# Attention scores on the full array, with zero-padded query copies made by POOL

**Trace summary.** How to read it: one execution, slowest core, us unless ns; L and a number is a source line. 1 busy time by engine, 2 the same in 40 slices (tenths; PEclk the granted TensorE clock), 3 DMA queues, 4 the chain that set the end, 5 groups by cost and what they waited for, 6 DMA issues and landing times.

```text
span 2220.6 us, 64643 instructions; the slowest of 8 cores (2212.3 to 2220.6 us)
## 1 busy us (share of the span) xinstructions
PE 1985.1 (89%) x23700; PEld 1071.6 (48%) x23700; DVE 1180.8 (53%) x1665; ACT 2020.4 (91%) x2253; POOL 222.5 (10%) x257
## 2 busy tenths in 40 slices
PE   1268888888889999999999999999999999999777
PEld 1235555554445555555555555555555555555333
DVE  5767777777656565211285564111465553112783
ACT  3479999999999999999999999999999999998561
POOL 3421111111100000000000000000000000000000
PEclk9999999999999999999999999999999999999898
DMA  8947666677744443344444343544443332432234
GB/s 270 326 147 218 188 175 183 184 196 196 210 140 121 116 114 104 100 129 130 125 128 111 112 116 93 135 134 122 123 129 110 109 112 84 126 110 68 85 105 165
DMA packets 126684, 313.62 MB, mean 141 GB/s; under 512 B 15280, under 2 KB 19376, under 8 KB 120240
## 3 DMA queue, kind: packets, MB, share of 16 engines
q1 hardware_dynamic: 117936, 282.19, 44.7%
q0 software_dynamic: 8448, 27.30, 3.7%
HBM read 250.45 MB, written 58.99 MB: 139 GB/s over the span
## 4 chain that ended last, share of the span: by engine, by line
PE 52%; ACT 28%; issue 7%; DVE 6%; DMA 5%; ACTq 1%; SPq 0%; DVEq 0%; POOL 0%; POOLq 0%
ACT e L731 27%; PE sc L802 18%; PE aux L902 17%; PE nv L837 16%; DMA xb<-x_tok 3%; DVE st L434 1%; DVE att L477 1%; PE aux L866 1%; DMA w2q<-wo 1%; DMA w1t<-w1q 1%; DVE tz L630 1%; ACT vall L711 1%; ACTq L730 1%; DMA b2q<-b2f 0%; DMA kb<-Kd 0%
## 5 line engine op out<-in xcount | busy, mean ns | idle before, releaser
L731 ACT ACTIVATE e<-sc 128x1024 bf16<-128x1024 f32 x2048 | 1889.2, 1099 | 21.1 <-PE sc L802 17.2
L802 PE MATMUL sc<-kb 64*128 64x512 bf16 x4096 | 804.8, 382 | 84.6 <-ACT e L731 66.9
L837 PEld LDWEIGHTS nv<-vb,e 128*128 128x128 bf16 x12800 | 533.1, 98 | 294.1 <-issue 208.5
L837 PE MATMUL nv<-vb,e 128*128 128x65 bf16 x12800 | 657.4, 194 | 4.5 <-DVE att L477 3.9
L802 PEld LDWEIGHTS sc<-kb 64*128 64x128 bf16 x4096 | 242.6, 92 | 361.1 <-issue 321.4
L902 PE MATMUL aux<-xq,w1t 128*128 128x512 bf16 x1024 | 352.5, 388 | 17.5 <-DVE xq L631 9.8
L902 PE MATMUL aux<-hq,w2t 128*128 128x512 bf16 x960 | 324.1, 385 | 10.7 <-DMA w2t<-w2q 9.0
L837 PE MATMUL nv<-vall,e 128*128 128x65 bf16 x3584 | 185.3, 195 | 3.0 <-issue 1.7
L553 DVE TENSOR_SCALAR ta<-aux,b2q 128x512 f32<-128x512 f32 x22 | 16.5, 751 | 296.0 <-PE aux L902 295.7
L531 DVE TENSOR_SCALAR ta<-aux,b1q 128x512 f32<-128x512 f32 x96 | 72.0, 750 | 187.5 <-PE aux L902 185.9
L837 PEld LDWEIGHTS nv<-vall,e 128*128 128x128 bf16 x3584 | 142.9, 98 | 53.2 <-issue 53.2
(11 more groups left out here) (98 smaller groups left out, 1148.2 us busy)
## 6 DMA issues: line engine op xcount, KB each, us to landing
kb<-Kd SPq DMA_DIRECT2D x192, 256.0 KB, 3.5
vb<-Vd SPq DMA_DIRECT2D x175, 260.0 KB, 3.0
xb<-x_tok SPq DMA_DIRECT2D x16, 2048.0 KB, 11.6
wl<-w_piece SPq DMA_DIRECT2D x64, 512.0 KB, 4.8
w1t<-w1q SPq DMA_DIRECT2D x128, 256.0 KB, 3.1
w2t<-w2q SPq DMA_DIRECT2D x32, 1024.0 KB, 6.1
Kd<-kb SPq DMA_DIRECT2D x64, 256.0 KB, 6.4
Vd<-vall SPq DMA_DIRECT2D x49, 260.0 KB, 5.8
```

The costliest lines, as they stand in the source:

```text
L731: a.activation(t["e"][k % NE], t["sc"][k % 2], AF.Exp, bias=t["shift"], scale=1.0).then_inc(S["exp"], 1)
L802: ins = te.matmul(t["sc"][k % 2][:, h * SW:(h + 1) * SW], kb[rows, kt * 128:(kt + 1) * 128], kb[rows, s * SW:(s + 1) * SW], start=True, st ...
L837: ins = te.matmul(t["nv"][h][:, q, :], e[:, h * SW + q * 128:h * SW + (q + 1) * 128], vb[:, 1 + j * VC + h * HD:1 + j * VC + (h + 1) * HD] ...
```

**Timings so far.**

| | us |
|---|---|
| time, median of 3 runs (2226.03 to 2227.38) | 2226.86 |
| the profiled execution | 2222.16 |
| its span on the slowest core | 2220.6 |
| PE busy | 1985.1 (89%) |
| ACT busy | 2020.4 (91%) |
| DVE busy | 1180.8 (53%) |
| POOL busy | 222.5 (10%) |
| ACT, exponentials `e<-sc`, 2048 instructions | 1889.2 |
| PE, scores `sc<-kb`, 4096 matmuls | 804.8 |

**Task.**

```python
def _L0_attn_ref(x):
    xh = x.reshape(B, T, H, hd)
    x_centered = xh - jnp.mean(xh, axis=1, keepdims=True)
    corr = jnp.einsum('bthd,bThd->bhtT', x_centered, x_centered)
    corr = jax.nn.softmax(corr, axis=-1)
    return jnp.einsum('bhtT,bThd->bthd', corr, xh).reshape(B, T, D)
...
x = x + _L0_attn_ref(_layernorm(x, axis=-1))
x = x + _L0_ffn_ref(_layernorm(x, axis=-1), w1, b1, w2, b2)
```

**Change tried.** Both heads' score matmuls now use one stationary key tile of 128 partitions. The moving operand is a new buffer `qz` of 128x1024: its first 512 columns hold the first head's queries in the upper 64 partitions and zeros below, its last 512 columns the second head's queries in the lower 64 partitions and zeros above. Two `qz` alternate between pairs of heads. DVE fills the first one, POOL the others, ahead of the pair's start. The tiles `e` are six instead of eight.

```diff
-NE = 8
+NE = 6
...
+def padded_queries(g, t, S, n):
+    s, p = n // NP, n % NP
+    if n >= NP:
+        g.wait_ge(S[f"l_k{n % 2}"], 128 * ((n - NP) // 2 + 1))
+    elif n:
+        g.wait_ge(S["kev"], 8 * (n - 1) + 1)
+    if n >= 2:
+        g.wait_ge(S["qk"], (n - 1) * NKT)
+        g.wait_ge(S["acc"], 2 * (n - 1))
+    for h in range(2):
+        rows = slice(h * 64, (h + 1) * 64)
+        g.tensor_copy(t["qz"][n % 2][rows, h * SW:(h + 1) * SW], t["kb"][n % 2][rows, s * SW:(s + 1) * SW]
+                      ).then_inc(S["qz"], 1)
+        g.wait_ge(S["qz"], 2 * (n - 1) + h + 1)
...
+        if gr == NG - 1:
+            for x in t["qz"]:
+                g.memset(x, 0.0).then_inc(S["zero"], 1)
+            g.wait_ge(S["zero"], 2)
...
                 for j in range(8):
                     store_w(p * 8 + j)
+                    if j == 4:
+                        padded_queries(g, t, S, n + 1)
             else:
                 for i in range(NPH):
+                    if i == 28 and n + 1 < NPAIR:
+                        padded_queries(g, t, S, n + 1)
...
+    v.wait_ge(S["zero"], 2)
     for part in (slice(0, 1024), slice(1024, T)):
...
+        if part.start == 0:
+            v.wait_ge(S["kcent"], 1)
+            for h in range(2):
+                rows = slice(h * 64, (h + 1) * 64)
+                v.tensor_copy(t["qz"][0][rows, h * SW:(h + 1) * SW], t["kb"][0][rows, 0:SW]).then_inc(S["qz0"], 1)
...
+        if kt == 0 and n == 0:
+            te.wait_ge(S["qz0"], 2)
+        elif kt == 0:
+            te.wait_ge(S["qz"], 2 * n)
         for h in range(2):
-            rows = slice(h * 64, (h + 1) * 64)
-            ins = te.matmul(t["sc"][k % 2][:, h * SW:(h + 1) * SW], kb[rows, kt * 128:(kt + 1) * 128],
-                            kb[rows, s * SW:(s + 1) * SW], start=True, stop=True,
-                            tile_position=(h * 64, 0))
+            ins = te.matmul(t["sc"][k % 2][:, h * SW:(h + 1) * SW], kb[:, kt * 128:(kt + 1) * 128],
+                            t["qz"][n % 2][:, h * SW:(h + 1) * SW], start=True, stop=True)
         ins.then_inc(S["qk"], 1)
```

More of the change, by code:

```diff
@@ L1040, in build_program @@
         t["xb4"] = [x.rearrange("p (j g c) -> p j g c", j=4, g=NP, c=128) for x in t["xb"]]
+        t["qz"] = two("qz", [128, 2 * SW], BF16)
         t["att"] = sb("att", [128, SW], F32)
@@ L1086, in build_program @@
         t["aux"] = [ps(f"aux{i}", [128, SW], F32) for i in range(2)]
-        names = ["init", "l_c", "dve", "act", "stat", "rstd", "norm_a", "norm_p", "nmr", "tp", "kt_ev", "ktp", "kev", "s_v7",
+        names = ["init", "zero", "qz", "qz0", "l_c", "dve", "act", "stat", "rstd", "norm_a", "norm_p", "nmr", "tp", "kt_ev", "ktp", "kev", "s_v7",
                  "kcent", "qk", "exp", "av", "ev_nv", "attT", "identf", "resid", "acc", "psq", "lnsum", "auxev", "rstd2", "xq", "hq", "ffn",
```

**Predicted.** The prediction took the loop through one score tile, with no slack left, to hold ACT to 0.953 us per key tile. Added to the kernel before, 73 us for the loop and some 5 us for the rest gave 2305 us, range 2250 to 2340.

**Effect.** Slower: a run takes 4.4% more time than it did.

The kernel became slower: 2323.03 us against 2226.45 us, a ratio of 1.0442 with a 95% interval of 1.0422 to 1.0462, that is 97 us. The profiled execution took 2323.07 us.

A forecast was written before the change was run, and what follows sets the result against it.

The forecast's parts named there:

- ACT sets the pace, PE is close behind: In attention, an ACT exponential starts every 0.917 us; PE's shortest cycle is 0.885 us and stays near 0.90.
- The loop's length: Exponential, handover, scores, handover through one score tile in attention: from 1.83 to 1.905 us for two key tiles.
- The term of 73 us: Attention loop at 0.953 us per key tile instead of 0.917: 0.036 us more, over 2048 tiles.
- The rest: Some 5 us for extra feed-forward matmul phases, six exponential tiles, clearing padded buffers and POOL's copies, mostly beside the path.
- The strongest way to a time like that of before: Shorter handovers or exponentials keep the attention loop under 1.83 us: about 2220 us; chances: faster 0.05, within 0.2% 0.06.

**Why the prediction was right, and where it was short.**

**The main cause.** The two score matmuls of a key tile used to run side by side on the two halves of the array, both done in 0.39 us; on the full array they run one after the other and take 0.59 us. PE could bear the added work. But the scores come later, and that lengthens the loop through each of the two score tiles: exponential, handover to PE, scores, handover to ACT, with 0.15 us for each handover. It took 1.83 us with slack in it and takes 1.91 us with none. ACT, the engine that sets the pace, is held to that loop: 0.955 us per key tile instead of its own 0.917. The exponentials' busy time rose from 1889.2 to 1964.4 us. One run put 256 of the 1024 score columns of a key tile behind the handover, as columns of zeros, so that the scores were ready 0.11 us sooner and PE streamed as much as in the changed kernel: the busy time was 1892.6 us, and the kernel took 1.0145 times the time of before. With the old score matmuls put back alone it was 1889.6 us, and the kernel took 1.0079 times the time of before. The changed kernel takes 1.0442 times.

**ACT sets the pace, PE is close behind: right.** ACT's pace was put at 0.917 us, from two starts that give only 0.92; four starts in a row of the kernel before, at 401.03, 401.95, 402.87 and 403.78, give 0.917. It is ACT's own pace: with the scores ready 0.11 us sooner than in the changed kernel the starts were still 0.917 us apart (418.76 to 421.51 in three steps), while each exponential took 1.05 us instead of 1.14. PE's shortest cycle before was read as 0.885 us from rows that give 0.89, which changes nothing. It was predicted to stay about 0.90 us; the timeline of the changed kernel beside the feed-forward work has one of 0.89 us (1603.30 to 1604.19):

```profile
1603.30 0.59 PE L837 MATMUL sc<-qz,kb 128*128 128x512 bf16 x2
1603.73 0.41 PE L871 MATMUL nv<-vb,e 128*128 128x65 bf16 x8
1603.98 0.38 PE L936 MATMUL aux<-hq,w2t 128*128 128x512 bf16 x1
1604.19 0.59 PE L837 MATMUL sc<-qz,kb 128*128 128x512 bf16 x2
```

The gaps of about 0.1 us around the score pair are gone: from the start of its scores to the next matmul the kernel before took 0.32 us for 512 columns on either half, the changed one 0.43 us for 1024. From the start of the matmul ahead of the scores to the scores it was 0.32 us (1496.93 to 1497.25) and is 0.21 (1603.98 to 1604.19). The page "TensorEngine Tiling (Array Packing)" of the Trainium skill says in its section "Key Properties" that a change of tiling mode drains TensorE, and that tiles of one mode can run matmuls in parallel. The trace of before fits both: two matmuls in 0.39 us, and gaps of about 0.1 us on each side.

**The loop's length: right.** The changed loop was put at 1.905 us, with the shortest exponential on record (1.005 us) in place of the usual one (1.14 us), and 1.91 us was measured. The usual duration held 0.135 us of waiting behind the exponential before it, which a loop can give away. That the two agree to 0.01 us is partly luck: the exponentials in the loop take 1.02 us, not 1.005, and the score pair 0.59, not 0.60. The term of 73 us came out as 75.2 us of busy time. The page "ScalarE: Activation LUTs" of the Trainium skill gives, in its section "Step-by-step: what each stage is for", 0.833 ns per element for every function; for 1024 columns an estimate by that page is 0.853 us. This case measures more, 0.917 us from one exponential to the next, and the measured pace is the one that counts.

**The rest: mis-sized.** Some 5 us were given to all else together: stretches with an extra feed-forward matmul, six exponential tiles instead of eight, the clearing of the padded buffers and the copies. The idle time ahead of the exponentials rose by 25.7 us, and the kernel with only the old score matmuls put back still lost about 18 us. That is why the kernel lost 97 us and not the 78 forecast. The feed-forward matmuls are not what was missed: without most of them, in one run, the changed kernel was still 1.0417 times the kernel before, about 6 us less than with them. What was missed are these:

- the start, 3.8 us later in the profiled executions;
- a single pause of 7.2 us at the end of the first slice;
- short waits for a free exponential tile. ACT waited 30.2 us for the value matmuls, the pause included, and none before. Most of it, the pause apart, comes at the seventh key tile of the pairs of heads, 0.3 to 1.3 us each. Against them, waits for scores fell from 17.2 to 3.8 us. Eight tiles instead of six took 12 us off the idle time in the trace; that the time follows was not settled.

Of the start, 1.5 us were there before the first instruction that the change added: the last transposes began at 129.48 instead of 127.97 us. The first score matmuls of the changed kernel and of the kernel before are these:

```profile
134.50 1.01 PE L837 MATMUL sc<-qz,kb 128*128 128x512 bf16 x2 [3.07 <-DVE qz L481]
131.49 0.61 PE L802 MATMUL sc<-kb 64*128 64x512 bf16 x2 [1.56 <-DVE kb L448]
```

PE now waits 3.07 us for DVE, which waits for the clearing and copies the first queries, instead of 1.56 us. The pair then takes 1.01 us instead of 0.61. ACT's wait after that ends only with the last store of the values, which POOL issues behind the clearing.

The pause shows in the timeline of POOL in the changed kernel:

```profile
614.54 0.54 POOL L400 DMA_DIRECT2D w2q<-wo  x1 [6.70 <-DVE wo L448]
631.42 1.34 POOL L351 COPY qz<-kb 64x512 bf16<-64x512 bf16 x2 [16.34 <-DMA kb<-Kd]
633.37 1.07 POOL L400 DMA_DIRECT2D w2q<-wo  x2 [0.60 <-POOL qz L351]
```

and in the waits of the changed kernel at that place (in all, times, longest us), first PE's and then ACT's:

```profile
PE nv L871 <- DVE att L509: 5.5, 1, 5.5
```

```profile
ACT e L763 <- PE nv L871: 7.3, 2, 7.2
```

DVE's timeline stands between them:

```profile
624.76 1.23 DVE L448 SCALAR_TENSOR_TENSOR wo<-ta,tb 128x1024 bf16<-128x1024 f32 x1
637.90 1.23 DVE L441 SCALAR_TENSOR_TENSOR ta<-wl 128x1024 f32<-128x1024 f32 x1 [11.92 <-DMA w2q<-wo]
...
643.40 0.42 DVE L509 TENSOR_TENSOR att<-nv,rest 128x256 f32<-128x256 f32 x1
```

POOL's copy waits 16.34 us for the next pair's keys to be loaded, and two weight stores stand behind it in POOL's queue. DVE sits idle for 11.92 us until a store frees a staging tile, finishes its last piece of weights, and only then empties `nv`, up to 643.8 us; PE waits 5.5 us for that and ACT 7.2 us for PE. This order of causes is read from the queues and the waits; no run moved the copy alone. The pause is there with the old score matmuls too (6.2 us), and with eight exponential tiles (4.6 us, as a wait for scores), so it comes neither from the array nor from the six tiles alone. In the kernel before, ACT's longest wait there was 0.7 us.

**The strongest way to a time like that of before** was that the loop would stay within 1.83 us, and it did not: it took 1.91. It was back at 1.83 us only with a quarter of the score columns moved behind the handover (419.95 to 421.78), or with the old score matmuls (401.64 to 403.48).

**What to carry to other kernels.**

Where two engines pass two buffers back and forth, add up the whole turn (work, handover, work, handover) with the shortest duration of each instruction seen, and compare it with two periods of the slower engine: the difference, here about 0.14 us, is all that may be added to either side's latency, whatever its busy share says. Two half-array matmuls side by side took 0.39 us, as long as a single full-array one of the same columns (0.38 us), so filling the array with zeros doubles the columns in the loop and saves only the gaps of about 0.1 us at the switch. A wait put into a queue in which stores stand behind it delays those as well, even where its own work is small: here two copies of 1.34 us in all stood behind a wait of 16.34 us, and the two stores behind them.

**What the runs showed of the hardware.**

- With no slack the exponentials of the changed kernel start 0.99 and 0.92 us apart in turn (at 419.12, 420.11, 421.03 and 422.02), not evenly, while each score tile comes round every 1.91 us: two loops that each keep their own time.
- Taking most of the feed-forward matmuls under the attention out of the kernel before won nothing, where about 2205 us had been expected: 2222.25 against 2221.0 us. In the stretch from 1100 to 1600 us PE was busy 420.9 us instead of 492.2, and the granted clock there was 0.98 instead of 1.00.
- After the one pause PE's clock was down. PE had waited 5.45 us for DVE, and then ran at a granted clock of 0.50, which is 1.2 GHz of 2.4, for some 5.6 us. A score pair took 1.04 to 1.06 us there (645.27, 646.58, 648.31) and 0.59 again from 650.67. The stretch table of PE (stretch, length, busy and count, granted clock, DMA share, GB/s) and its timeline in the changed kernel show it:

```profile
636.00:643.90 7.90, 1.76 (x14) 0.93 0.02 6
643.90:649.50 5.60, 5.53 (x49) 0.50 0.56 166
649.50:656.00 6.50, 5.73 (x74) 0.99 0.91 237
```

```profile
643.97 0.60 PE L871 MATMUL nv<-vb,e 128*128 128x65 bf16 x8 [5.45 <-DVE att L509]
...
645.27 1.06 PE L837 MATMUL sc<-qz,kb 128*128 128x512 bf16 x2
...
646.58 1.04 PE L837 MATMUL sc<-qz,kb 128*128 128x512 bf16 x2
```
